# Reordering keys, softmax sums and probability copies in a fused attention and expert kernel

## What was changed

Only the order of instructions within three engines' programs changes; no work is added or taken away. In a turn, TensorE transposes the first two parts of keys between the two value projections and the third part behind them, where all three stood behind; ScalarE copies the third part ahead of two probability copies. VectorE takes the self-attention's softmax sums ahead of step 4 of the window attention, where they stood behind it. ScalarE copies the probabilities of step 4 ahead of the exponentials of step 5. At the end of a turn TensorE transposes the third part of the next keys behind the first expert, and weighs the last values ahead of the next scores. Ahead of the turns, one weight product is moved up, the first scores down, and ScalarE copies the second keys ahead of the first exponentials.

```diff
--- before.py
+++ after.py
@@ -767,13 +767,14 @@
                     attend(d + 1, 3)
                 pe.wait_ge(sa_mask.sem, sa_mask.at(d, 2))
                 values(d, u, 0)
+                pe.wait_ge(sa_mask.sem, sa_mask.at(d, 4))
+                if ahead >= 1:
+                    turn_keys(d + 1, 1, (0, 1), (0, 1))
                 values(d, u, 1)
-                pe.wait_ge(sa_mask.sem, sa_mask.at(d, 4))
-                if ahead >= 1:
-                    turn_keys(d + 1, 1, (0, 1), (0, 1))
+                if ahead >= 1:
+                    turn_keys(d + 1, 1, (0, 1), (2,))
                     weigh_values(d + 1, 2)
                     turn_probs(d + 1, 3, 2)
-                    turn_keys(d + 1, 1, (0, 1), (2,))
                     scores(d + 1, 4)
                 turn_self_probs(d, 0)
                 pe.wait_ge(va_cop.sem, va_cop.at(d, 2))
@@ -798,12 +799,14 @@
                 turn_rows_of_x(d, 0)
                 turn_rows_of_x(d, 1)
                 if ahead >= 2:
-                    turn_keys(d + 2, 0, (0, 1), (0, 1, 2))
+                    turn_keys(d + 2, 0, (0, 1), (0, 1))
                 expert(d, 0)
                 if ahead >= 2:
+                    turn_keys(d + 2, 0, (0, 1), (2,))
+                if ahead >= 1:
+                    weigh_values(d + 1, PAIRS_T - 1)
+                if ahead >= 2:
                     scores(d + 2, 0)
-                if ahead >= 1:
-                    weigh_values(d + 1, PAIRS_T - 1)
                 expert(d, 1)
 
             turn_queries(PAIRS - 2, 0)
@@ -814,16 +817,15 @@
             pe.wait_ge(normed.sem, normed.at(PAIRS, 0))
             pe.wait_ge(v_copied.sem, v_copied.at(PAIRS, 0))
             fold(0, (6, 7, 0, 1), (2, 3))
-            fold(1, (2, 3, 0, 1), (0,))
+            fold(1, (2, 3, 0, 1), (0, 1))
             pe.wait_ge(q_copied.sem, q_copied.at(PAIRS, 0))
             pe.wait_ge(s_zero, 3)
             turn_keys(0, 0, (4, 5), (0, 1, 2))
             pe.wait_ge(folded_act, 1)
-            scores(0, 0)
-            fold(1, (2, 3, 0, 1), (1,))
-            turn_keys(0, 1, (5, 4), (0, 1, 2))
             pe.wait_ge(folded_dve, 1)
             fold(1, (2, 3, 0, 1), (2,))
+            scores(0, 0)
+            turn_keys(0, 1, (5, 4), (0, 1, 2))
             pe.wait_ge(keys_cop.sem, keys_cop.at(0, 3 * PT))
             attend(0, 1)
             fold(1, (2, 3, 0, 1), (3,))
@@ -1130,17 +1132,21 @@
                 act.wait_ge(sa_sub.sem, sa_sub.at(d, 2))
                 nc.scalar.activation(pa[:, 1], pa[:, 1], ACT.Exp).then_inc(sa_exp.sem, 1)
                 if ahead >= 1:
+                    copy_keys(d + 1, 1, (0, 1), (2,))
                     copy_probs(d + 1, 6)
                     copy_outputs(d + 1, 1 - u, 2)
                     copy_probs(d + 1, 7)
-                    copy_keys(d + 1, 1, (0, 1), (2,))
                     exp_scores(d + 1, 8)
                     exp_scores(d + 1, 9)
                 for j in range(PT):
                     act.wait_ge(pa_tr.sem, pa_tr.at(d, j + 1))
                     nc.scalar.copy(pa_t[:, j, 0:4].rearrange("p h n -> p (h n)"), bank[2 * j][:]).then_inc(pa_act.sem, 1)
                 if ahead >= 1:
-                    attend(d + 1, 1 - u, 5)
+                    copy_probs(d + 1, 8)
+                    copy_outputs(d + 1, 1 - u, 3)
+                    copy_probs(d + 1, 9)
+                    exp_scores(d + 1, 10)
+                    exp_scores(d + 1, 11)
                     copy_outputs(d + 1, 1 - u, 4)
                 for j in range(PT):
                     act.wait_ge(oa_tr.sem, oa_tr.at(d, j + 1))
@@ -1157,10 +1163,11 @@
                     nc.scalar.copy(x_t[:, j].rearrange("p k n -> p (k n)"), bank[2 + j][:]).then_inc(x_cop.sem, 1)
                 if ahead >= 2:
                     copy_keys(d + 2, 0, (0, 1), (0, 1, 2))
+                if ahead >= 1:
+                    copy_outputs(d + 1, 1 - u, PAIRS_T - 1)
+                if ahead >= 2:
                     exp_scores(d + 2, 0)
                     exp_scores(d + 2, 1)
-                if ahead >= 1:
-                    copy_outputs(d + 1, 1 - u, PAIRS_T - 1)
 
             copy_folded(0, (6, 7))
             act.wait_ge(s_weights, 16 * (WPARTS + 6))
@@ -1169,9 +1176,9 @@
                 act.wait_ge(q_stored[u], 16 * (PAIRS // 2 + 1))
                 act.wait_ge(kv_stored[u], 16 * (PAIRS // 2 + 1))
             copy_keys(0, 0, (4, 5), (0, 1, 2))
+            copy_keys(0, 1, (5, 4), (0, 1, 2))
             exp_scores(0, 0)
             exp_scores(0, 1)
-            copy_keys(0, 1, (5, 4), (0, 1, 2))
             attend(0, 0, 1)
             copy_folded(1, (2, 3))
             for m in range(2, 6):
@@ -1503,15 +1510,16 @@
                 subtract_top(d, 1)
                 for j in range(PT):
                     add_value_bias(d, j)
+                for j in range(PT):
+                    dve.wait_ge(sa_exp.sem, sa_exp.at(d, j + 1))
+                    nc.vector.tensor_reduce(sum_a[:, j], pa[:, j].rearrange("p h b t -> p (h b) t"), AX.X, ALU.add).then_inc(sa_sum.sem, 1)
+                    dve.wait_ge(sa_sum.sem, sa_sum.at(d, j + 1))
+                    nc.vector.reciprocal(rec_a[:, j], sum_a[:, j]).then_inc(sa_rec.sem, 1)
                 if ahead >= 1:
                     attend(d + 1, 4)
                 for j in range(PT):
                     dve.wait_ge(pa_tr.sem, pa_tr.at(d, j + 1))
                     nc.vector.tensor_copy(pa_t[:, j, 4:8].rearrange("p h n -> p (h n)"), bank[1 + 2 * j][:]).then_inc(pa_dve.sem, 1)
-                for j in range(PT):
-                    nc.vector.tensor_reduce(sum_a[:, j], pa[:, j].rearrange("p h b t -> p (h b) t"), AX.X, ALU.add).then_inc(sa_sum.sem, 1)
-                    dve.wait_ge(sa_sum.sem, sa_sum.at(d, j + 1))
-                    nc.vector.reciprocal(rec_a[:, j], sum_a[:, j]).then_inc(sa_rec.sem, 1)
                 if ahead >= 1:
                     attend(d + 1, 5)
                 for j in range(PT):
```

More of the change, by code:

```diff
@@ L769, in turn @@
                 values(d, u, 0)
-                values(d, u, 1)
                 pe.wait_ge(sa_mask.sem, sa_mask.at(d, 4))
@@ L773, in turn @@
                     turn_keys(d + 1, 1, (0, 1), (0, 1))
+                values(d, u, 1)
+                if ahead >= 1:
+                    turn_keys(d + 1, 1, (0, 1), (2,))
                     weigh_values(d + 1, 2)
                     turn_probs(d + 1, 3, 2)
-                    turn_keys(d + 1, 1, (0, 1), (2,))
                     scores(d + 1, 4)
@@ L800, in turn @@
                 if ahead >= 2:
-                    turn_keys(d + 2, 0, (0, 1), (0, 1, 2))
+                    turn_keys(d + 2, 0, (0, 1), (0, 1))
                 expert(d, 0)
                 if ahead >= 2:
-                    scores(d + 2, 0)
+                    turn_keys(d + 2, 0, (0, 1), (2,))
                 if ahead >= 1:
                     weigh_values(d + 1, PAIRS_T - 1)
+                if ahead >= 2:
+                    scores(d + 2, 0)
                 expert(d, 1)
```

## What the kernel has to compute

```python
def cond(x):                 # window attention, paged keys and values
    q = rope(rms(x @ Wq.T)); k = rope(rms(x @ Wk.T)); v = x @ Wv.T
    k_all, v_all = gather(k_blocks, v_blocks, block_tables)   # with the new rows
    s = einsum('bghtd,bgsd->bghts', q, k_all) * 256.0 ** -0.5
    p = softmax(where(allowed, s, -inf))
    return einsum('bghts,bgsd->bghtd', p, v_all) @ Wo.T

def attn(c):                 # self-attention, 64 rows
    q, k, v = c @ Wq.T + bq, c @ Wk.T + bk, c @ Wv.T + bv
    p = softmax(where(causal, q @ k.T / sqrt(32), -inf))
    return (p @ v) @ Wo.T + bo

h = x + attn(cond(x))
e = einsum('bsi,bio->bso', h, W[id]) + b[id]
out = h + routed_block(e)    # the 8 rows per sequence with the top scores
```

## Where the time went without the edit

| | |
|---|---|
| time, median of 3 runs | 1027.8 us (1027.6 to 1028.3) |
| the profiled execution: time, span | 1025.51 us, 1023.7 us |
| PE (TensorE) busy | 919.4 us, 90% of the span |
| VectorE (DVE), ScalarE (ACT), GpSimd (POOL) busy | 580.6 us, 348.7 us, 305.3 us |
| mean granted clock of TensorE | 0.968 of full speed |
| PE's share of the chain of waits that ended last | 69% |

### Profiler output for the unedited kernel

One profiled execution on the slowest core, in us unless ns is written; L12 is line 12 of the kernel. 1 busy time (PEld: TensorE's weight loads), 2 busy tenths in 40 slices (PEclk: granted clock), 3 DMA queues, 4 the chain that ended last, 5 costly groups with the idle time before them and its releaser, 6 DMA issues.

```text
span 1023.7 us, 16657 instructions
## 1 busy us (share of the span) xinstructions
PE 919.4 (90%) x5242; PEld 568.5 (56%) x5242; DVE 580.6 (57%) x1372; ACT 348.7 (34%) x1232; POOL 305.3 (30%) x325
## 2 busy tenths in 40 slices
PE   6689799889899889899889899898997699999996
PEld 2334344447657647657557566576573344747862
DVE  6698863333746735638537547468363474714950
ACT  2343443343443524433434344434321112722100
POOL 6300025356156445445534543560101100000000
PEclk9899899998999999999999999999999799999999
DMA  6543344023425516326246146145193643003420
GB/s 196 174 174 127 118 135 146 14 83 104 150 77 185 176 65 223 111 92 226 75 137 206 53 142 199 53 160 171 63 330 152 226 139 149 1 22 147 161 83 20
DMA packets 48557, 134.72 MB, mean 132 GB/s; under 512 B 16011, under 2 KB 16107, under 8 KB 41058
## 3 DMA queue, kind: packets, MB, share of 16 engines
q1 hardware_dynamic: 30848, 97.62, 27.2%
q0 software_dynamic: 12576, 23.64, 8.1%
q10 hardware_dynamic: 5042, 12.33, 3.5%
HBM read 128.75 MB, written 21.55 MB: 147 GB/s over the span
## 4 chain that ended last, share of the span: by engine, by line
PE 69%; DVE 8%; issue 6%; ACT 6%; POOL 2%; DMA 1%; DVEq 0%; ACTq 0%; POOLq 0%
PE bank L677 6%; PE bank L901 6%; PE bank L748 6%; PE bank L705 6%; PE bank L966 5%; PE bank L733 5%; PE bank L686 5%; PE bank L579 5%; PE bank L650 4%; PE bank L661 4%; PE bank L639 4%; PE bank L696 3%; PE bank L952 3%; PE bank L988 3%; PE bank L613 2%
## 5 line engine op out<-in xcount | busy, mean ns | idle before, releaser
L579 PE MATMUL bank<-arena 128*128 128x512 f32 x256 | 121.3, 629 | 28.4 <-DVE arena L1342 20.2
L1083 ACT ACTIVATE arena<-arena 128x320 f32<-128x320 f32 x128 | 70.9, 556 | 169.9 <-DVE arena L1420 169.8
L579 PEld LDWEIGHTS bank<-arena 128*128 128x128 f32 x256 | 50.2, 201 | 90.1 <-issue 88.1
L1420 DVE CUSTOM_DVE_ANT_0 arena<-bank,arena 128x320 f32<-128x320 f32 x128 | 57.9, 490 | 62.2 <-PE bank L639 49.3
L1682 POOL DMA_INDIRECT arena<-kv_new,arena x80 | 79.9, 999 | 36.2 <-issue 25.6
L1682 POOL DMA_INDIRECT arena<-in_cache,arena x64 | 66.4, 1038 | 29.5 <-issue 16.0
L1739 POOL TENSOR_TENSOR arena<-arena 128x512 f32<-128x512 f32 x16 | 25.4, 1590 | 153.4 <-DVE arena L1479 153.4
L639 PE MATMUL bank<-arena 64*128 64x320 f32 x256 | 52.4, 485 | 19.6 <-DVE arena L1420 11.0
L1014 ACT ACTIVATE arena<-bank 128x64 f32<-128x64 f32 x192 | 39.6, 256 | 86.7 <-PE bank L579 75.5
L1089 ACT COPY arena<-bank 128x384 f32<-128x384 f32 x128 | 59.7, 479 | 26.3 <-PE bank L661 26.1
L1721 POOL TENSOR_SCALAR arena<-arena 128x320 f32<-128x320 f32 x32 | 45.3, 1416 | 71.1 <-DVE arena L1420 67.9
(11 more groups left out here) (190 smaller groups left out, 1750.3 us busy)
## 6 DMA issues: line engine op xcount, KB each, us to landing
arena<-in_w_exp SPq DMA_DIRECT2D x32, 1024.0 KB, 8.7
xh_rows<-arena SPq DMA_DIRECT2D x16, 512.0 KB, 3.1
arena<-in_f_qkv SPq DMA_DIRECT2D x8, 1024.0 KB, 9.5
arena<-in_w_main ACTq DMA_DIRECT2D x10, 512.0 KB
arena<-in_x_t ACTq DMA_DIRECT2D x16, 256.0 KB, 2.7
kv_new<-arena SPq DMA_DIRECT2D x16, 256.0 KB, 2.2
q_turned<-arena SPq DMA_DIRECT2D x16, 256.0 KB, 2.3
arena<-q_turned SPq DMA_DIRECT2D x16, 256.0 KB, 3.4
```

What stands on the lines that cost most here:

```text
L579: mm = pe.matmul(bank[2 * u + part][:], x_in[:, u, k, :], w_qkv[:, k, 512 * part:512 * part + 512], start=(k == 0), stop=(k == KD - 1))
L1083: nc.scalar.activation(cols, cols, ACT.Exp, bias=neg_c[:, s % 4:s % 4 + 1], scale=-1.0, accum_out=sum_c[:, s % 4:s % 4 + 1]).then_inc(expe ...
```

## Timing with the edit

The kernel now needs 3.0% less time.

| | before | after |
|---|---|---|
| time, median | 1028.05 us (1027.6 to 1029.58, 4 runs) | 997.81 us (996.01 to 999.07, 4 runs) |
| ratio after to before, 95% interval | | 0.9702 [0.968, 0.9724] |
| the profiled execution: time, span | 1025.51 us, 1023.7 us | 999.07 us, 997.3 us |
| PE busy | 919.4 us (90%) | 916.9 us (92%) |
| PE's share of the chain of waits that ended last | 69% | 77% |

The change takes 30.2 us by the medians. The profiled execution after is the slowest of its four, and the one before is faster than each of the four runs behind the median of its kernel.

A forecast was written before the change was run, and what follows sets the result against it. The prediction took TensorE to set the pace in the turns. It summed 29 us from seven turns, 3 us from six and 2 us before them, less 1 us, to about 32 us, 996 us; it predicted 997 us, range 988 to 1011 us.

The forecast's parts named there:

- waits of 1.6 us for VectorE's masks: TensorE at the scores of step 6, seven turns: 1.6 us a turn would go, as VectorE reaches step 5's masks earlier.
- 0.9 us for ScalarE's copied probabilities: TensorE waiting for step 4's probabilities, seven turns: about 0.9 us a turn would go, copies no longer standing behind exponentials.
- 2.5 us forecast: VectorE in a turn: step 5's masks would come some 2.5 us earlier with the sums ahead of step 4.
- The 1.0 us that TensorE waited for keys at step 4: Scores of step 4, seven turns: 1.0 us would vanish but come back as step 5's scores wait for step 4's masks.
- The clock: Behind the 1.6 and 0.9 us waits: granted clock 0.61 over 4.4 us, costing about 1.7 us a turn, would recover.
- the division of the self-attention's outputs: In some turns: an allowance of 1 us lost to this division.
- The six waits of 0.5 us for a key bank: TensorE in six turns: about 0.5 us each would go, 3 us in all.
- the wait of 2.6 us for a key bank: Before the turns: this TensorE wait would go, of which about 2 us should stay gained.
- The case for no gain: Sums delay step 4's masks by 3 us in seven turns, new clock drop of 1.7 us: about 1030 us; slower 0.03.

## Looking back

### Why the prediction held in its sum, and where its terms were off

The forecast was 997 us, between 988 and 1011 us; measured were 997.81 us, from 1028.05 us, a ratio of 0.9702 [0.968, 0.9724]. The waits and their cause were forecast rightly; that the median comes within 1 us of 997 us is in part luck, as the terms below show.

**The main cause.** In each turn the window attention has eight steps, numbered 0 to 7. VectorE took the self-attention's softmax sums, 3 us of work, between the masks of steps 4 and 5, at a place where TensorE, which is busy 90% of the span, needed the masks of step 5 next. Moving the sums ahead of step 4 put them into time in which VectorE waited for TensorE anyway: 2.8 to 3.5 us ahead of step 4's masks in each of the seven turns before, and 3.46 us in the third:

```profile
418.45 0.49 DVE L1420 CUSTOM_DVE_ANT_0 arena<-bank,arena 128x320 f32<-128x320 f32 x1 [3.46 <-PE bank L639]
```

With the sums alone moved, 0.55 us of this idle time are left in the third turn, and step 4's masks still start only when TensorE has made the scores. With this part alone, the kernel took 999.46 us against 1026.59 us of the kernel before on the same chip, a ratio of 0.9727 [0.9708, 0.9746]. With everything changed but this part it took 1007.72 us.

**The waits of 1.6 us for VectorE's masks, at the scores of step 6, and of 0.9 us for ScalarE's copied probabilities, at the weighing behind them, would go: right.** The masks of step 5 start 41.5 us into the third turn where they started at 44.1 us, 2.6 us earlier against 2.5 us forecast. In the trace after, the scores of step 6 and the weighing behind them follow without idle time in all seven turns. The prediction gave the second wait to the new order of the probability copies as well; beside the early sums that was not needed. With the copies back in their old order the weighing came only 0.14 us later in a turn, as early masks also make early exponentials. With the sums put back and the copies in their new order that wait is gone too, so either is enough.

**The 1.0 us that TensorE waited for keys at step 4 would go and be given back at step 5: right.** With the keys moved and the sums early, the scores of step 5 wait 0.90 us for step 4's masks: the second half of the self-attention's value bias starts only when the second value projection is done, which the keys now delay, and the sums stand between it and the masks. With the keys moved alone this wait is absent, and 0.81 and 0.89 us stayed gained in the fourth and seventh turn, whose mean clock was that of before. So the two parts don't add: alone the sums gave 27.1 us and the keys 10.7 us, while the whole change, which has more in it, gave 30.2 us in its own comparison.

**The clock: right in kind, too large by a third.** The prediction charged 1.7 us in each of seven turns for the granted clock's fall behind these waits, 11.9 us. The profiled execution before shows that fall in four turns only: over the 4.4 us behind the waits the granted clock is 0.61 or 0.62 in turns two to five and 1.00 in the first, sixth and seventh. The four became 4.8 to 5.0 us shorter where the others became 2.3 to 2.9 us shorter, so by the lengths the fall cost about 2 us each, 8 us in all. The step that failed was to read one turn, which had the fall, as all seven; a windows view by turns would have shown it. The waits are the same, 1.62 and 0.89 us, in a turn with the fall and in one without. With the keys moved alone they are there too, and the clock fell in two of seven turns. In the executions that were not profiled the number of falls is not known. The Trainium skill, in "TensorE: Matmul & The Clock Gate", section "What's actually happening", says that the monitor behind the gate runs free of the kernel, so that the moment at which the clock changes shifts from run to run. Falls in four of seven equal turns, and in two of seven in another kernel with the same waits, fit such a shift, but no run here shows the monitor itself or that it is the reason.

**The small terms.** The prediction allowed 1 us in some turns for the division of the self-attention's outputs. That loss did not come in the turns of the changed kernel, where the transposes behind the division start without idle time; it appears, as 0.32 to 0.51 us a turn, with the sums put back. The six waits of 0.5 us for a key bank, 3 us, went as predicted; the part that removes them was not run alone, and the seven turns of the whole change are only 2.3 us shorter than with the sums alone, so not all of the 3 us is seen in time. Ahead of the turns 1.5 us were gained where 2 us were expected (1.1 to 3.1 us over three kernels with the new order there against three with the old): the wait of 2.6 us for a key bank went, and TensorE waits 1.87 us for the first divided probabilities in its place. The terms as the prediction wrote them, 29, 3 and 2 us less 1 us, come to 33 us and not to its 32 us, and its sum gave 996 us beside the forecast of 997 us. With 8 us for the clock in place of 11.9 us they come to 29 us, between the 26.4 us of the two profiled executions and the 30.2 us of the medians; the 3.8 us between these two figures are in no trace.

**Behind the seven turns** that have window attention beside them the profiled execution after is 2.77 us longer than the one of before, which the prediction has not. Of this 1.55 us fall in the last turn, where TensorE now waits 2.6 us for VectorE's copies of transposed probabilities, which stand behind the sums, and waited 2.2 us for the division before. That is 0.4 us; the rest is not shown to belong to the change, as the last turn and what follows took 286.7 to 288.8 us in the four other kernels that were run, with early and late sums alike.

**The case for no gain** said that the sums would push step 4's masks back by their full 3 us. They didn't: the sums alone caused no wait at step 5 at all, as their 3.0 us nearly fit into the 2.8 to 3.5 us in which VectorE had been idle. Only together with the moved keys was there one, of 0.9 us.

### What to carry to other kernels

Where an engine with slack serves the one without, look not at its busy share but at what stands just ahead of the piece that the other waits for: moving independent work of 3 us into the same engine's idle time was worth nearly the whole gain here (27.1 us alone, 30.2 us with all the rest), while the other moves, which take away waits of 0.5 to 1.0 us a turn that the trace shows, added little to it. Gains from two waits on one engine are not summed before that engine's new order has been written out in time: work that becomes ready earlier may find the engine busy with something else. And a loop's cost is taken from all its turns: a stretch that differs in clock between equal turns counts only as often as it is seen.

### What was not expected of the hardware

Behind equal waits the clock fell in some turns and not in others. The fence shows two turns with the keys moved alone, both with waits of 1.62 and 0.89 us on TensorE ahead of step 6; the first is the third turn, the second the fourth.

```profile
421.16 0.81 PE L639 MATMUL bank<-arena 64*128 64x320 f32 x4 [1.62 <-DVE arena L1421]
422.87 0.88 PE L650 MATMUL bank<-arena 128*64 128x128 f32 x12 [0.89 <-ACT arena L1090]
423.68 1.09 PE L727 MATMUL bank<-arena 128*128 128x128 f32 x8
...
490.32 0.81 PE L639 MATMUL bank<-arena 64*128 64x320 f32 x4 [1.62 <-DVE arena L1421]
492.02 1.18 PE L650 MATMUL bank<-arena 128*64 128x128 f32 x12 [0.89 <-ACT arena L1090]
493.13 1.97 PE L727 MATMUL bank<-arena 128*128 128x128 f32 x8
```

The same eight transposes (the third and the last line) take 1.09 us in the third turn, where the granted clock stays 1.00, and 1.97 us in the fourth, where it is 0.67 from 491.0 to 495.4 us, a mix of the levels of 2.4 and 1.2 GHz. In no profiled turn of the kernels with early sums, nor with the sums put back (a wait of 1.62 us and one of 0.32 to 0.51 us), did the mean clock of turns two to seven fall below 1.00. What decides between equal turns stays open.
